# Moving the norm, routing, scatter, gather and combine steps of a fused MoE, scan and MoE kernel within its tile stream

## What was changed

The transposes T of later norms move from a tile's end to between its `first` and `second`, X1 follows after `second`, and each scan starts one tile later with a schedule of half-states that begins with two in the second half of its first tile. On ScalarE the product with D moves to just before the third half-state, and GpSimd waits for it later. R2 of segments 2 and 3 moves from a tile's end to between `first` and `second`. S becomes two steps of four indirect DMAs each; in segment 2 the norm of the other half, with its power on GpSimd, stands between them. In segment 3 both scatter steps come ahead of gather G 2, which now waits for them. The combines C 0 and C 3 are split, and C 2 comes six tiles later.

```diff
--- before.py
+++ after.py
@@ -108,9 +108,12 @@
 
 
 def half_states(first, n, part):
-    a = PER_TILE * (n - first)
+
+    a = PER_TILE * (n - first) - 1
     a, b = (a, a + 2) if part == 0 else (a + 2, a + PER_TILE)
-    return range(min(a, HALVES), min(b, HALVES))
+    if n == first:
+        a, b = (0, 0) if part == 0 else (0, 2)
+    return range(a, b)
 
 
 def slot_loads(h, m):
@@ -125,20 +128,36 @@
 
 S1, S2, S3 = SEG_TILES, 2 * SEG_TILES, 3 * SEG_TILES
 SCHEDULE = [
-    ("N", "P", 0), ("T", "P", 0), ("R1", 0), ("start",), ("R2", 0), ("S", 0),
+    ("N", "P", 0), ("T", "P", 0), ("R1", 0), ("start",), ("R2", 0), ("S", 0, 0), ("S", 0, 1),
     ("tiles", 0, 6), ("N", "P", 1), ("tiles", 6, 8), ("T", "P", 1), ("tiles", 8, 9), ("R1", 1),
-    ("tiles", 9, 10), ("R2", 1), ("S", 1), ("tiles", 10, S1 - 2), ("O", 0), ("G", 0), ("tiles", S1 - 2, S1),
-    ("C", 0, 0, TT), ("N", "A", 0), ("tiles", S1, S1 + 1), ("T", "A", 0), ("X1", 0),
-    ("scan", S1 + 1, S1 + 12, 0), ("first", S1 + 12), ("Y", 0), ("N", "P", 2), ("second", S1 + 12),
-    ("tiles", S1 + 13, S1 + 14), ("T", "P", 2), ("O", 1), ("G", 1), ("R1", 2),
-    ("tiles", S1 + 14, S1 + 15), ("R2", 2), ("S", 2), ("tiles", S1 + 15, S2 - 1), ("C", 1, 0, 2),
-    ("tiles", S2 - 1, S2), ("C", 1, 2, TT), ("N", "A", 1), ("tiles", S2, S2 + 1), ("T", "A", 1), ("X1", 1),
-    ("scan", S2 + 1, S2 + 12, 1), ("first", S2 + 12), ("Y", 1), ("N", "P", 3), ("second", S2 + 12),
-    ("tiles", S2 + 13, S2 + 14), ("T", "P", 3), ("R1", 3),
-    ("tiles", S2 + 14, S2 + 15), ("O", 2), ("G", 2), ("R2", 3), ("S", 3), ("tiles", S2 + 15, S3), ("C", 2, 0, TT),
-    ("tiles", S3, S3 + 13), ("O", 3), ("G", 3), ("tiles", S3 + 13, TILES - 1), ("C", 3, 0, TT),
+    ("tiles", 9, 10), ("R2", 1), ("S", 1, 0), ("S", 1, 1), ("tiles", 10, S1 - 2), ("O", 0), ("G", 0),
+    ("tiles", S1 - 2, S1 - 1), ("C", 0, 0, 2), ("tiles", S1 - 1, S1), ("C", 0, 2, TT), ("N", "A", 0),
+    ("tiles", S1, S1 + 1), ("first", S1 + 1), ("T", "A", 0), ("second", S1 + 1), ("X1", 0),
+    ("scan", S1 + 2, S1 + 13, 0), ("first", S1 + 13), ("Y", 0), ("N", "P", 2), ("second", S1 + 13),
+    ("O", 1), ("G", 1), ("first", S1 + 14), ("T", "P", 2), ("second", S1 + 14), ("R1", 2),
+    ("first", S1 + 15), ("R2", 2), ("S", 2, 0), ("second", S1 + 15), ("C", 1, 0, 2),
+    ("tiles", S2 - 1, S2), ("C", 1, 2, TT), ("N", "A", 1), ("S", 2, 1),
+    ("tiles", S2, S2 + 1), ("first", S2 + 1), ("T", "A", 1), ("second", S2 + 1), ("X1", 1),
+    ("scan", S2 + 2, S2 + 13, 1), ("first", S2 + 13), ("Y", 1), ("N", "P", 3), ("second", S2 + 13),
+    ("first", S2 + 14), ("T", "P", 3), ("second", S2 + 14), ("O", 2), ("R1", 3),
+    ("first", S2 + 15), ("R2", 3), ("S", 3, 0), ("S", 3, 1), ("G", 2), ("second", S2 + 15),
+    ("tiles", S2 + 16, S3 + 6), ("C", 2, 0, TT), ("tiles", S3 + 6, S3 + 13), ("O", 3), ("G", 3),
+    ("tiles", S3 + 13, TILES - 2), ("first", TILES - 2), ("C", 3, 0, 3), ("second", TILES - 2), ("C", 3, 3, TT),
     ("tiles", TILES - 1, TILES),
 ]
+
+
+def last_ahead_of_overflow(s):
+    last = None
+    for step in SCHEDULE:
+        if step[0] in ("tiles", "scan"):
+            last = step[2] - 1
+        elif step[0] == "second":
+            last = step[1]
+        elif step == ("O", s):
+            return last
+
+
 NORM = {key: k for k, key in enumerate(x[1:] for x in SCHEDULE if x[0] == "N")}
 
 
@@ -459,10 +478,10 @@
                             sp.sem_inc(s_none, 1)
                     with sp.Else():
                         sp.sem_inc(s_none, 1)
-                elif kind == "C" and step[1] == 2:
+                elif kind == "C" and step[1] == 2 and step[3] == TT:
                     sp.wait_ge(s_comb, 3 * TT)
                     sp.dma_start(out[0:HALF, :].rearrange("(t p) h -> p t h", p=P), xres[:, 0:TT, :]).then_inc(s_fin, 16)
-                elif kind == "C" and step[1] == 3:
+                elif kind == "C" and step[1] == 3 and step[3] == TT:
 
                     sp.wait_ge(s_comb, 4 * TT)
                     sp.wait_ge(s_ev, TILES - 1)
@@ -597,7 +616,7 @@
                 second(n)
 
             def overflow(s):
-                o, n = s_o[s], last_routed(s)
+                o, n = s_o[s], last_ahead_of_overflow(s)
                 q = n % 2
                 pe.wait_ge(s_pos, s + 1)
                 more = pe.value_load(limit[0:1, s:s + 1], min_val=0, max_val=OVER_MAX)
@@ -772,7 +791,7 @@
 
             def overflow(s):
                 o = s_o[s]
-                q = last_routed(s) % 2
+                q = last_ahead_of_overflow(s) % 2
                 act.wait_ge(s_pos, s + 1)
                 more = act.value_load(limit[0:1, s:s + 1], min_val=0, max_val=OVER_MAX)
                 with act.If(more > 0):
@@ -803,6 +822,11 @@
             def states(first, n, part, h):
                 for g in half_states(first, n, part):
                     m, d = g // KC, g % KC
+                    if g == KC:
+                        act.wait_ge(s_dtx, KC * (h + 1))
+                        for k in range(KC):
+                            ins = nc.scalar.activation(xnt[:, k, :], xnt[:, k, :], ACT.Copy, scale=dpar[:, k:k + 1])
+                        ins.then_inc(s_skip, 1)
                     if m == 0:
                         act.wait_ge(s_dt, KC * h + d + 1)
                     else:
@@ -846,12 +870,6 @@
                     start, last, h = step[1:]
                     for n in range(start, last):
                         states(start, n, 0, h)
-                        if n == start:
-                            act.wait_ge(s_dtx, KC * (h + 1))
-                            for d in range(KC):
-                                ins = nc.scalar.activation(xnt[:, d, :], xnt[:, d, :], ACT.Copy,
-                                                           scale=dpar[:, d:d + 1])
-                            ins.then_inc(s_skip, 1)
                         body(n)
                         states(start, n, 1, h)
                 elif kind == "first":
@@ -881,27 +899,29 @@
                         pool.dma_start(xg_dram[s % 2][0:HALF, :].rearrange("(t p) h -> p t h", p=P),
                                        xn["P"]).then_inc(s_rows[s], 16)
                 elif kind == "S":
-                    s = step[1]
-                    if s < 2:
+                    s, part = step[1:]
+                    if part == 1:
+                        pool.wait_ge(s_sc[s], N_SC // 2)
+                    elif s < 2:
                         pool.wait_ge(s_clr[s], 16)
-                    pool.wait_ge(s_pos, s + 1)
-                    if s >= 2:
+                    elif s == 2:
                         for t in range(TT):
                             pool.wait_ge(s_gat[t], 2 * 16 * s)
-                    for t in range(TT):
+                    pool.wait_ge(s_pos, s + 1)
+                    for t in range(part * (TT // 2), (part + 1) * (TT // 2)):
                         for j in range(2):
                             nc.gpsimd.indirect_dma_start(
                                 out=xg_dram[s % 2],
                                 out_offset=bass.IndirectOffsetOnAxis(ap=pos[:, s, j, t:t + 1], axis=0),
                                 in_=xn["P"][:, t, :], in_offset=None).then_inc(s_sc[s], 16)
-                        if t == TT // 2 - 1:
-                            pool.wait_ge(s_sc[s], N_SC // 2)
                 elif kind == "G":
                     s = step[1]
                     for q in range(2):
 
                         pool.wait_ge(s_y[q], 16 * moves(last_routed(s), q, routed))
                     pool.wait_ge(s_odone, s + 1)
+                    if s == 2:
+                        pool.wait_ge(s_sc[3], N_SC)
                     pool.wait_ge(s_clr[2], 32)
                     if s > 0:
                         pool.wait_ge(s_comb, TT * s)
@@ -933,12 +953,13 @@
                     for g in range(KC):
                         pool.wait_ge(s_dtx, KC * h + g + 1)
                         input_of(g)
-                    pool.wait_ge(s_skip, h + 1)
                     for g in range(HALVES):
                         d = g % KC
                         if g + KC < HALVES:
                             input_of(g + KC)
                         pool.wait_ge(s_hc, HALVES * h + g + 1)
+                        if g == 0:
+                            pool.wait_ge(s_skip, h + 1)
                         pool.wait_ge(s_acc, HALVES * h + max(g - KC + 1, 0))
                         nc.gpsimd.tensor_tensor(xnt[:, d, :], xnt[:, d, :], hh[:, d, :], ALU.add).then_inc(s_acc, 1)
 
```

## The program it belongs to

```python
x = x + 0.5 * ffn(layernorm(x))      # x: 1024 tokens x 256, fp32
x = x + ssm(layernorm(x))
x = x + 0.5 * ffn(layernorm(x))

def ffn(x):                          # 8 experts, top 2, inner size 640
    scores = sigmoid(x @ w_router.T)
    w, i = top_k(scores, 2); w = w / w.sum()
    comb = zeros(T, 8).at[t, i].add(w)
    expert_out = (silu(x @ wg[e].T) * (x @ wu[e].T)) @ wd[e].T   # each e
    out = einsum('te,teh->th', comb, expert_out)
    return out + both shared experts, same form, on all tokens

def ssm(x):                          # 4 sequences of 256 steps, 16 states
    p = x @ W_xproj.T
    dt, Bm, Cm = softplus(p[..., :256]), p[..., 256:272], p[..., 272:]
    h = exp(dt * A) * h + dt * Bm * x          # step by step over time
    return (h * Cm).sum(states) + D * x
```

## Where the time went without the edit

| what | value |
|---|---|
| measured, median of 3 | 558.28 us |
| profiled execution, its own time | 560.26 us |
| span of the profile | 558.3 us |
| PE busy | 522.4 us (94%) |
| DVE busy | 327.4 us (59%) |
| POOL busy | 231.5 us (41%) |
| ACT busy | 157.6 us (28%) |
| PE idle before L648 (norm's transposes), waiting for DVE L1039 | 13.1 us in 3 waits, the longest 9.4 (at the start) |
| PE idle before L659, waiting for ACT L821 | 2.4 us in 3 |
| PE idle before L682, waiting for ACT L821 | 1.6 us in 2 |
| a gate and up block of 40 matmuls (L492), as at 185.70 us | 4.63 us |
| granted clock, 157 to 168 us / 175 to 184 us / 184 to 191 us | 0.69 / 0.81 / 1.00 |
| granted clock, 318 to 325 us / 413 to 420 us | 0.76 / 0.76 |

### Profiler output for the unedited kernel

The page is one execution under the profiler, slowest core; times in us unless marked ns, Lnnn a source line. Parts: engine busy times, 40 slices in busy tenths (PEclk is TensorE's granted clock), DMA queues, the critical chain, the costliest instruction groups (busy, mean ns, idle before and its releaser), DMA issues. The chain is left out here.

```text
span 558.3 us, 11040 instructions
## 1 busy us (share of the span) xinstructions
PE 522.4 (94%) x4356; PEld 423.1 (76%) x4357; DVE 327.4 (59%) x654; ACT 157.6 (28%) x336; POOL 231.5 (41%) x208
## 2 busy tenths in 40 slices
PE   2999999999978999999998899999999989999995
PEld 2998998448937999546896799884478989954695
DVE  3553335512546999995596699999656522222224
ACT  1111122222117444451311844444221111222210
POOL 1022000220415999992354499999302520000041
PEclk9999999999978999999999999999989999999999
DMA  7999788210305456531221456454101320110021
GB/s 230 398 407 353 275 305 290 69 67 22 95 14 136 119 124 150 148 91 31 93 86 50 126 125 120 134 148 111 30 11 51 105 75 29 39 39 12 19 60 65
DMA packets 41988, 67.70 MB, mean 121 GB/s; under 512 B 5040, under 2 KB 24752, under 8 KB 41936
## 3 DMA queue, kind: packets, MB, share of 16 engines
q1 hardware_dynamic: 31344, 44.69, 27.6%
q10 hardware_dynamic: 7024, 12.19, 6.0%
q0 software_dynamic: 3568, 10.10, 5.4%
HBM read 48.74 MB, written 18.22 MB: 120 GB/s over the span
## 5 line engine op out<-in xcount | busy, mean ns | idle before, releaser
L492 PEld LDWEIGHTS ps<-xt,w_gu 128*128 128x128 f32 x1360 | 161.1, 197 | 11.7 <-ACT xt L746 8.2
L492 PE MATMUL ps<-xt,w_gu 128*128 128x128 f32 x1360 | 165.1, 282 | 4.7 <-ACT xt L746 4.2
L965 DVE SCALAR_TENSOR_TENSOR hb<-hb,ps 128x640 f32<-128x640 f32 x68 | 55.5, 817 | 152.2 <-ACT hb L728 152.0
L517 PE MATMUL ps<-w_dn,hb 128*128 128x256 f32 x520 | 120.7, 379 | 0.0
L517 PEld LDWEIGHTS ps<-w_dn,hb 128*128 128x128 f32 x520 | 94.9, 190 | 10.8
L728 ACT ACTIVATE hb<-ps 128x640 f32<-128x640 f32 x68 | 47.4, 697 | 160.9 <-PE ps L492 148.2
L911 POOL DMA_INDIRECT region<-yg_rows,ypos x32 | 31.0, 968 | 146.0 <-DMA yg_rows<-ob 128.7
L492 PEld LDWEIGHTS ps<-xnt,w_gu 128*128 128x128 f32 x720 | 85.9, 197 | 1.6 <-issue 0.8
L492 PE MATMUL ps<-xnt,w_gu 128*128 128x128 f32 x720 | 86.7, 281 | 0.0
L943 POOL TENSOR_TENSOR xnt<-xnt,hh 128x512 f32<-128x512 f32 x64 | 81.5, 1277 | 0.0
L1010 DVE TENSOR_TENSOR_SCAN ps<-ps,region 128x512 f32<-128x512 f32 x64 | 78.2, 1222 | 0.3 <-POOL region L930 0.2
(11 more groups left out here) (102 smaller groups left out, 321.8 us busy)
## 6 DMA issues: line engine op xcount, KB each, us to landing
bcb<-bc_rows SPq DMA_DIRECT2D x22, 512.0 KB, 5.1
region<-bc_rows SPq DMA_DIRECT2D x10, 512.0 KB, 4.8
xg<-xg_rows SPq DMA_DIRECT2D x34, 128.0 KB
w_gu<-in_wg SPq DMA_DIRECT2D x4, 640.0 KB, 13.2
w_gu<-in_wu SPq DMA_DIRECT2D x4, 640.0 KB, 14.4
w_dn<-in_wd SPq DMA_DIRECT2D x4, 640.0 KB, 16.8
w_gu<-in_wg ACTq DMA_DIRECT2D x4, 640.0 KB, 4.7
w_gu<-in_wu ACTq DMA_DIRECT2D x4, 640.0 KB, 5.7
```

The lines of the kernel that those rows point to most:

```text
L492: last = nc.tensor.matmul(gup(p)[:, c * P:(c + 1) * P], w_gu4[:, e, k, c * P:(c + 1) * P], x, start=(k == 0), stop=(k == KC - 1))
L517: ins = nc.tensor.matmul(outp(p), hb[:, p, c * P:(c + 1) * P], w_dn4[:, e, c, :], start=(c == 0), stop=(c == IC - 1))
L965: nc.vector.scalar_tensor_tensor(out=h, in0=h, scalar=1.0, in1=gup(p)[:, 0:I], op0=ALU.add, op1=ALU.mult).then_inc(s_a, 1)
```

## Timing with the edit

The edit saved 1.5% of the run time.

The changed kernel takes 549.86 us, the median of 4 runs (548.8 to 551.05), against 558.28 us before: a ratio of 0.985, 95% interval 0.983 to 0.987. Its profiled execution took 549.61 us with a span of 547.5 us. The span is 10.8 us shorter than that of before, more than the 8.4 us of the medians, since the profiled execution of before was 2.0 us above its own median; the traces are therefore read for places, the medians for sums.

A forecast was written before the change was run, and what follows sets the result against it. TensorE, busy 94% of the span, was taken to bound the kernel. Gains of together 21 us less costs of 10 (ranks 6, scans 4) gave net 11 us, so 547.3 us, between 542 and 554.

The forecast's parts named there:

- The waits at the first and second norm of the scans: Before each scan, TensorE waiting for VectorE's norm and the slower clock behind it: gains of 5.5 and 2.1 us.
- ScalarE's work ahead of the copy at each scan start: Half-states and product with D delay the tile's copy and slow the next block; later half-states gain 2 x 3.8 = 7.6 us.
- The half-states and the product with D: At both scan starts, doing the half-states later frees the copy wait and the slow block: a gain of 7.6 us.
- given back in the scans: Scans lose slack as TensorE comes earlier and half-states begin later: a cost of 2 us each, 4 in all.
- The routing scores: R1 of segments 2 and 3 loses two waits of 0.8 us and one slow block of about 1.6: 3.2 us gained.
- The wait for the last segment's rows: Segment 3's wait of 2.1 us goes, since its scatter no longer queues behind a gather.
- The end: At the kernel's end the eight combine products stay on VectorE but start a little earlier: a gain of 0.6 us.
- The ranks in mid-tile: Segments 2 and 3: VectorE's ranks hold back an eviction; TensorE waits about 2.3 us twice, costing 6 us with slower clock.
- The feared slower outcome: VectorE and GpSimd fall a tile behind in the scans and rank waits double: 562 us; slower by over 0.2% given 0.06.

## Afterwards

### Why the prediction came out right, and which steps missed

The main cause of the measured gain is the new start of the two scans. With transposes, projection, scan and half-states put back and all else kept, the changed kernel rose from 549.86 to 557.29 us, 7.4 of the 8.4 us gained (the two were timed apart, which makes the 7.4 uncertain by some 2 us). With only the half-states and the product with D put back it rose by 3.6 us; the other 3.8, by difference, are those of the transposes in mid-tile and the projection behind the tile. But this cause does not act alone: the same rearrangement in the kernel before gave 556.12 against 557.93 us, a difference within its interval. Its trace shows where it failed: at the second scan start the power of the norm, on GpSimd, queued behind eight scatters, VectorE idled 4.70 us for it, and TensorE 5.18 us for VectorE. In the changed kernel, where the power stands between the two halves of the scatter, VectorE waits 1.16 us for it. No run added only that split, so how much of the difference it makes up is not shown.

Step by step. The lead below is how much earlier the changed kernel's TensorE starts the same tile's down product; the profiled execution of before was 2.0 us above its median, so leads add up to more than the 8.4 us.

- The waits at the first and second norm of the scans, predicted at 5.5 and 2.1 us together with the slow clock, and ScalarE's work ahead of the copy at each scan start, predicted at 7.6 us: 15.2 together. The lead grows by 15.4 us over the two places (1.3 to 10.2 and 4.9 to 11.5 us), so as gains of these places the sizes hold. But moving the transposes and the projection does not earn the first 7.6 alone: taking these moves back cost 3.8 us. The norm waits were then 1.59 and 0.79 us instead of 2.40 and 1.31, as the split combine and the power's earlier place had shortened them. And the norm, ahead of an eviction on VectorE, made a new wait of 1.16 us.
- The half-states and the product with D, predicted at 7.6 us less 4 us given back in the scans, 3.6 net. Measured 3.6 us, but partly by luck: with the old half-states the trace loses 3.8 and 2.4 us at the two starts and gets 1.0 and 0.8 us back in the scans, so the two terms were too large by 1.3 and 2.2 us. The wait of 2.1 us and the slow block of 6.36 instead of 4.63 us went at the first start, and 0.5 us of waiting was left at the second. The giving back shows in the lead, which falls from 10.2 to 8.9 us over the first scan and from 11.5 to 9.8 us over the second, 3.0 in all. GpSimd's last sum ends 0.65 us before TensorE takes the result instead of 3.7 us. TensorE never waits for GpSimd itself in the scans, only for evictions and copies that stand among the half-states; as an explanation, not shown by a run, GpSimd takes a product and a sum in 2.46 us for every half-state, 7.4 us for the three of a tile, where TensorE needs 6.85 us for a whole tile (183.53 to 190.38 in the kernel before).
- The routing scores, predicted at 3.2 us. The moved scores of the last segment fit: the lead grows by 2.85 us across them. No run isolates them.
- The wait for the last segment's rows, predicted to go because the scatter no longer queues behind a gather. The wait went, about 2.1 us, but this reason failed. With the gather put ahead of the scatter again the kernel took 550.29 us and did not wait for these rows. From the down product of tile 48 to that of tile 53 TensorE now takes 40.5 us instead of 36.3, since scores, ranks and the wait at the ranks lie between; the rows have time to land in either order. That room comes in part from the wait at the ranks: with the evictions ahead of the ranks TensorE took 36.3 us again and waited 0.25 us for the rows.
- The end, predicted at 0.6 us: the lead grows by 0.7 us from the last but one tile to the last eviction.
- The ranks in mid-tile, predicted to cost about 2.3 us of waiting twice and 6 us with the clock. This is the term that missed most. The waits are 2.75 us each, and the lead falls by 4.8 us at each place, 9.5 in all. Behind the first wait the granted clock is 0.66 between 284 and 289 us, so partly at 1.2 instead of 2.4 GHz; in a trace with the same waits and a granted clock of 1.00 behind them each place cost 3.1 us, so the slow clock makes up 1.7 of the 4.8. With the evictions ahead of the ranks the kernel took 544.9 us, 5.0 us less; in the traces 4.25 of 5.2 us fall in the last segment, with the slow clock's 1.7 among them. In segment 2 the wait moves to the next two evictions, 1.89 and 1.71 us, as ranks, combines and norm follow each other on VectorE.

So the net figure is near (11 us forecast, 8.4 measured), and the shortfall is mainly the ranks, 3.5 us dearer than forecast, against 1.0 us less given back in the scans. Of the 1.3 us of lead that are there by tile 12, ahead of any moved step, some 0.9 belong to the profiled execution of before, which paused twice where others do not. The feared slower outcome, VectorE and GpSimd a tile behind after the scans, did not come: there is no wait before the scan's result.

The Trainium skill, on its page "PSUM — Partial Sum Buffer", section "Engine vs sequencer instructions", says that the queues of ScalarE, VectorE and GpSimd are strictly first in, first out. The traces agree in both places told above: the eviction that stood behind 6.85 us of ranks did not pass them, nor did the power pass the scatters in front of it.

### What to carry to other kernels

Give each engine's short, urgent work (an eviction, a copy, the power of a norm) a place ahead of its long run of small work, and look at each engine's order by itself: the same step may stand in mid-tile for TensorE and behind an eviction for VectorE, which was worth 5.0 us here. Moving a stage later also moves what hangs on its end into the next stage, so test a move with the order of the auxiliary engines adapted as well as alone: alone it gave 1.8 us, within the interval; taken out of the whole, 7.4.

### What the runs showed that I had not expected

A wait of 2.75 us cost 4.8 us in the changed kernel's trace, since TensorE ran slow for the blocks behind it (a down product of 3.77 us instead of 2.32). But the length of the wait does not decide it: with the scan starts put back, waits of 2.77 and 2.74 us at the same places were followed by a down product of 2.33 us and a granted clock of 1.00, and each place cost 3.1 us. With only the half-states put back, the first of these waits (2.81 us) was followed by a clock of 1.00 and the second (2.75 us) by one of 0.66. With the evictions first, waits of 1.89 and 1.71 us left the clock at 1.00 too. What decides between the two outcomes is not shown; so, as an estimate from these traces, 3.3 us of the changed kernel's cost at the ranks may come and go.

The engines' work stayed the same and only its order changed: VectorE's busy time is 327.4 us before and 327.5 us after.
